# Expert masks applied by VectorE straight from PSUM, and gated query chunks added in pairs ahead of the transposes

**Profiler page.** One profiled execution on the slowest core, in us unless ns is written; L12 is line 12 of the kernel. 1 busy time (PEld: TensorE's weight loads), 2 busy tenths in 40 slices (PEclk: granted clock), 3 DMA queues, 4 the chain that ended last, 5 costly groups with the idle time before them and its releaser, 6 DMA issues.

```text
span 1574.6 us, 24691 instructions
## 1 busy us (share of the span) xinstructions
PE 1456.1 (92%) x9290; PEld 962.0 (61%) x9290; DVE 1068.1 (68%) x1948; ACT 557.8 (35%) x1230; POOL 915.5 (58%) x599
## 2 busy tenths in 40 slices
PE   4699899989999899989999899998999899998987
PEld 1487466756567465765567465774657655674566
DVE  6965777486865877577864868658775778557642
ACT  1321214631165213632155302642146311651064
POOL 0332566755756576637667557565676467664636
PEclk8799999999999999999999999999999999999998
DMA  9520311013110311003200211103110031000000
GB/s 313 179 88 1 81 43 46 1 33 83 27 35 1 87 27 34 29 8 81 54 35 1 69 46 27 35 2 87 27 61 1 16 98 29 28 1 7 1 1 8
DMA packets 35782, 72.13 MB, mean 46 GB/s; under 512 B 5857, under 2 KB 19378, under 8 KB 34002
## 3 DMA queue, kind: packets, MB, share of 16 engines
q1 hardware_dynamic: 33056, 61.93, 13.9%
q10 hardware_dynamic: 2610, 8.63, 1.5%
HBM read 59.60 MB, written 10.94 MB: 45 GB/s over the span
## 4 chain that ended last, share of the span: by engine, by line
PE 76%; DVE 11%; POOL 6%; ACT 3%; issue 3%; ACTq 1%; DMA 0%; SPq 0%; DVEq 0%; POOLq 0%
PE bank L1268 20%; PE bank L1314 8%; PE bank L1306 7%; PE bank L1329 7%; PE bank L1155 4%; PE bank L1282 4%; PE bank L1123 3%; PE bank L1100 2%; PE bank L1217 2%; PE bank L1206 2%; PE bank L1173 2%; POOL sel L742 2%; PE bank L1226 2%; PE bank L1162 2%; PE bank L1355 2%
## 5 line engine op out<-in xcount | busy, mean ns | idle before, releaser
L1268 PE MATMUL bank<-wqkv_s,x2T 128*128 128x512 f32 x960 | 465.7, 602 | 11.9 <-DVE oo L1754 8.4
L1754 DVE TENSOR_TENSOR yg<-bank,sg 128x512 f32<-128x512 f32 x336 | 220.3, 682 | 92.9 <-PE bank L1282 54.5
L1774 DVE TENSOR_REDUCE nmax<-bank 128x1 f32<-128x512 f32 x256 | 168.1, 680 | 165.9 <-PE bank L1306 165.1
L1268 PEld LDWEIGHTS bank<-wqkv_s,x2T 128*128 128x128 f32 x960 | 167.8, 192 | 153.1 <-issue 120.4
L565 POOL TENSOR_TENSOR yg<-oo,wins 128x1280 f32<-128x1280 f32 x56 | 140.0, 2520 | 152.9 <-DVE oo L1783 152.9
L877 ACT ACTIVATE pt<-bank 128x512 f32<-128x512 f32 x256 | 153.3, 599 | 155.7 <-PE bank L1314 154.9
L986 ACT ACTIVATE pr<-bank,nmax 128x512 f32<-128x512 f32 x256 | 175.3, 685 | 20.2 <-DVE nmax L1774 20.0
L1314 PE MATMUL bank<-ident,pr 128*128 128x128 f32 x1024 | 165.3, 284 | 4.2 <-ACT pr L986 4.2
L784 POOL TENSOR_TENSOR vv<-vv,yg 128x512 f32<-128x512 f32 x88 | 117.2, 1331 | 83.6 <-DVE yg L1754 76.3
L1306 PE MATMUL bank<-kT,qT 64*128 64x256 f32 x1024 | 145.2, 402 | 10.1 <-DVE yg L1754 8.9
L1314 PEld LDWEIGHTS bank<-ident,pr 128*128 128x128 f32 x1024 | 108.9, 140 | 73.9 <-issue 49.8
(11 more groups left out here) (256 smaller groups left out, 2335.9 us busy)
## 6 DMA issues: line engine op xcount, KB each, us to landing
vb<-v_scratch SPq DMA_DIRECT2D x32, 512.0 KB, 5.1
rb<-r_scratch SPq DMA_DIRECT2D x32, 512.0 KB, 6.6
rb<-pos_scratch SPq DMA_DIRECT2D x8, 1024.0 KB, 4.7
wqkv_s<-in_wqkv_dram ACTq DMA_DIRECT2D x1, 3840.0 KB, 14.5
xn<-xn_scratch SPq DMA_DIRECT2D x8, 256.0 KB, 4.9
xr<-in_x_dram SPq DMA_DIRECT2D x8, 256.0 KB, 9.9
v_scratch<-vb SPq DMA_DIRECT2D x8, 256.0 KB, 2.0
r_scratch<-rb SPq DMA_DIRECT2D x8, 256.0 KB, 2.0
```

The costliest lines, as they stand in the source:

```text
L1268: pe.matmul(bk[:, :], x2T[:, t * P:(t + 1) * P], wqkv_s[:, kind, e, :], start=True, stop=True)\
L1754: dve.tensor_tensor(gated(c).rearrange("p (h d) -> p h d", h=H), YB.bank(f"y{c}")[:, :].rearrange("p (h d) -> p h d", h=H), g5[:, t, 1 if ...
L1774: dve.tensor_reduce(nmax[:, a:a + 1], YB.bank(f"s{a}")[:, :], X, ALU.max, negate=True)\
```

**Timings so far.**

| | before |
|---|---|
| median of three launches | 1578.49 us |
| the profiled launch: its time / its span | 1576.47 us / 1574.6 us |
| TensorE matmul, busy | 1456.1 us (92%) |
| VectorE, busy | 1068.1 us (68%) |
| GpSimd, busy | 915.5 us (58%) |
| ScalarE, busy | 557.8 us (35%) |
| share of TensorE in the chain that ended last | 76% |
| share of VectorE / GpSimd in it | 11% / 6% |

**Task.**

```python
ss_g = sigmoid(x @ Ws) * ms                     # ms, md: masks of the 3 best of 5 experts, per head
sd_g = sigmoid(x @ Wd) * md
q = einsum('bthed,bthe->bhtd', q5, sd_g)        # a sum over the experts e
k = einsum('bthed,bthe->bhtd', k5, ss_g)
v = einsum('bthed,bthe->bhtd', v5, ss_g)
attn = softmax(einsum('bhid,bhjd->bhij', q * scale, k))
out = einsum('bhij,bhjd->bihd', attn, v)
o5 = einsum('bthd,dm->bthm', out, Wo).reshape(b, t, H, E, DIM)
return einsum('bthem,bthe->btm', o5, md)
```

**Change tried.** TAKES was empty and is now (2, 4): the gated query chunk 2 takes chunk 1 into it and chunk 4 takes chunk 3, by an addition on VectorE, and TensorE transposes chunks 0, 2 and 4 alone. At a turn, VectorE makes the masks times the reciprocal sums of a tile (128x40) and multiplies the turned output in PSUM by them, in two halves of 128x1280; the product with the reciprocals alone and GpSimd's mask products go. PLAN and FIRST, the orders of layer-0 stages, are changed in many places, of which a few are shown.

```diff
-TAKES = ()
+TAKES = (2, 4)
 TURNED = tuple(e for e in range(E) if e + 1 not in TAKES)
...
-    "POOL": ((-31, "dd"), (-13, "lerp"), (6, "lerp2"), (9, "kwe kv.0"), (17, "kv.1"), (21, "prod.0"),
-        (24, "prod.1 kv.2"), (54, "norm"), (67, "kv.3 prod.2 prod.3 gnsq"), (84, "gn3"), (96, "base")),
+    "POOL": ((-19, "dd lerp"), (6, "lerp2 kwe"), (19, "kv.0"), (39, "kv.1"), (61, "prod.0"),
+        (67, "prod.1 norm kv.2"), (82, "kv.3"), (84, "prod.2 prod.3"), (96, "gnsq gn3 base")),
...
+        winr = sb("winr", [P, 2, H * E])
...
 # GpSimd, l1_att
-                if r == 0 and 0 <= t < NT:
-                    gp.wait_ge(*TB.was_read(f"o{t}"))
...
-                    masked(gp, t, 0, zm_ready)
-                    if t + 1 < NT:
-                        masked(gp, t, 1, zm_ready)
...
                         if part == 0:
-                            gp.wait_ge(zm_ready, at(zm_ready) + 2 * t + 2)
+                            gp.wait_ge(*TB.was_read(f"o{t}"))
...
 # VectorE, l1_turn
-                if t >= 1:
-                    dve.wait_ge(zm_ready, at(zm_ready) + 2 * t)
+                wr = winr[:, t % 2, :].rearrange("p (h e) -> p h e", h=H)
+                dve.tensor_tensor(wr, wins[:, :].rearrange("p (t h e) -> p t h e", t=NT, h=H)[:, t],
+                                  rden[:, hs].unsqueeze(2).broadcast_to((P, H, E)), ALU.mult).then_inc(zw_s, 1)
+                dve.wait_ge(zw_s, at(zw_s) + t + 1)
                 dve.wait_ge(*TB.filled(f"o{t}"))
-                dve.tensor_tensor(oo[:, 0, :].rearrange("p (h d) -> p h d", h=H),
-                                  TB.bank(f"o{t}")[:, :].rearrange("p (h d) -> p h d", h=H),
-                                  rden[:, hs].unsqueeze(2).broadcast_to((P, H, DH)), ALU.mult).then_inc(t_dve, 1)
-                if t + 1 == NT:
-
-                    dve.wait_ge(*TB.was_read(f"o{t}"))
+                if t == 0:
+                    dve.wait_ge(*TB.filled(f"q{NT - 1}"))
+                    dve.wait_ge(sum_add, at(sum_add) + adds_before(NCHUNK))
+                else:
                     dve.wait_ge(*TB.filled(f"z{t - 1}"))
-                    masked(dve, t, 1, zm_dve)
+                for half in range(2):
+                    h4 = slice(half * HALF, (half + 1) * HALF)
+                    dve.tensor_tensor(
+                        yg[:, :].rearrange("p (h e d) -> p h e d", h=H, e=E)[:, h4],
+                        TB.bank(f"o{t}")[:, :].rearrange("p (h d) -> p h d", h=H)[:, h4].unsqueeze(2).broadcast_to((P, HALF, E, DH)),
+                        wr[:, h4].unsqueeze(3).broadcast_to((P, HALF, E, DH)), ALU.mult)                       .then_inc(t_dve if half else zm_ready, 1)
```

More of the change, by code:

```diff
@@ L49 @@
 PLAN = {
-    "SP": ((-127, "load"), (0, "vre kwe loadx wsum.0 wsum.1 wsum.3")),
-    "ACT": ((-4, "tanh lerp"), (1, "vre lerp2 kwe ge"), (12, "gqe gke"), (15, "smalle axe.0 axe.1 axe.2 axe.3"),
[14 rows of a table removed]
+    "SP": ((-127, "load"), (0, "loadx vre wsum.0 wsum.1 wsum.3 kwe")),
+    "ACT": ((-4, "tanh lerp"), (1, "vre lerp2 kwe ge gqe gke smalle"), (15, "axe.0 axe.1"), (45, "axe.2"),
[15 rows of a table added]
 }
@@ L433, in layers @@
         sum_add = ssem("sum_add", 2 * NT * (E - 1)); q_add = ssem("q_add", NT * len(TAKES)); max_done = ssem("max_done", NATT); rden_s = ssem("rden_s", NT)
-        tr_part = ssem("tr_part", NT * (len(TURNED) - 1)); half_add = ssem("half_add", 4 * (NT - 1)); zm_dve = ssem("zm_dve", 1); pv_done = ssem("pv_done", NATT // 2)
-        zm_ready = ssem("zm_ready", 2 * NT - 1); zt_done = ssem("zt_done", NT)
+        tr_part = ssem("tr_part", NT * (len(TURNED) - 1)); half_add = ssem("half_add", 4 * (NT - 1)); zw_s = ssem("zw_s", NT); pv_done = ssem("pv_done", NATT // 2)
+        zm_ready = ssem("zm_ready", NT); zt_done = ssem("zt_done", NT)
         p_units = [(f"xT{b}", "act") for b in range(B)]
@@ L559, in newton_step @@
                                      op0=ALU.add, op1=ALU.mult).then_inc(sem_, 1)
[L561 to L568, removed]
         def run(stages, names):
@@ L786, in l1_att @@
             def l1_att(a):
-                t, r = divmod(a - M_LAG, H)
-                if r == 0 and 0 <= t < NT:
-                    gp.wait_ge(*TB.was_read(f"o{t}"))
[L791 to L794, removed]
-                    masked(gp, t, 0, zm_ready)
-                    if t + 1 < NT:
-                        masked(gp, t, 1, zm_ready)
                 for part in range(3):
@@ L1347, in l1_z @@
                 for h in range(n):
[L1348 to L1351, removed]
+                    if t + 1 == NT and h % HALF == 0:
+                        pe.wait_ge(*((zm_ready, at(zm_ready) + t + 1) if h == 0 else TB.was_read(f"o{t}")))
                     for c in range(3):
                         w = min(P, E * DH - c * P)
-                        k = (h + (HALF if t + 1 == NT else 0)) % H * E * DH + c * P
+                        k = h * E * DH + c * P
                         mm = pe.matmul(bk[0:w, c * P:(c + 1) * P], yg[:, k:k + w], ident[:, :], is_transpose=True,
@@ L1779, in l1_turn @@
                 dve.wait_ge(rden_s, at(rden_s) + t + 1)
-                if t >= 1:
-                    dve.wait_ge(zm_ready, at(zm_ready) + 2 * t)
-                dve.wait_ge(*TB.filled(f"o{t}"))
-                dve.tensor_tensor(oo[:, 0, :].rearrange("p (h d) -> p h d", h=H),
-                                  TB.bank(f"o{t}")[:, :].rearrange("p (h d) -> p h d", h=H),
-                                  rden[:, hs].unsqueeze(2).broadcast_to((P, H, DH)), ALU.mult).then_inc(t_dve, 1)
-                if t + 1 == NT:
-                    dve.wait_ge(*TB.was_read(f"o{t}"))
-                    dve.wait_ge(*TB.filled(f"z{t - 1}"))
-                    masked(dve, t, 1, zm_dve)
+                if t == 0:
+                    dve.wait_ge(wins_ready, at(wins_ready) + 1)
+                if t >= 2:
+                    dve.wait_ge(*TB.was_read(f"o{t - 2}"))
+                wr = winr[:, t % 2, :].rearrange("p (h e) -> p h e", h=H)
+                dve.tensor_tensor(wr, wins[:, :].rearrange("p (t h e) -> p t h e", t=NT, h=H)[:, t],
+                                  rden[:, hs].unsqueeze(2).broadcast_to((P, H, E)), ALU.mult).then_inc(zw_s, 1)
+                dve.wait_ge(zw_s, at(zw_s) + t + 1)
+                dve.wait_ge(*TB.filled(f"o{t}"))
+                if t == 0:
+                    dve.wait_ge(*TB.filled(f"q{NT - 1}"))
+                    dve.wait_ge(sum_add, at(sum_add) + adds_before(NCHUNK))
+                else:
+                    dve.wait_ge(*TB.filled(f"z{t - 1}"))
+                for half in range(2):
[4 more added lines that the diff above has]
+                        wr[:, h4].unsqueeze(3).broadcast_to((P, HALF, E, DH)), ALU.mult)                       .then_inc(t_dve if half else zm_ready, 1)
             def l1_fin(t):
```

**Outcome.** Change in run time: -2.5%.

The changed kernel took 1539.36 us (median of four launches, 1537.29 to 1540.72) against 1579.05 us for the kernel before beside it: ratio 0.9751, 95% interval 0.9729 to 0.9773, 39.7 us faster. The profiled launch took 1540.44 us with a span of 1538.6 us.

The account below looks back on a forecast made before the run. The prediction took the kernel to be bound by TensorE, with unequal margin by stage. Its terms: 1578 - 20 (transposes) + 10 (later score maxima) - 4 (last tile), layer-0 order zero, giving 1564 us, range 1538 to 1590.

Parts of the forecast that it names:

- the term for the masks: At the turns, mask products move from GpSimd to VectorE: 10 us lost to later score maxima, 4 us back at last tile.
- the zero for the order: Layer-0 stages: replanning them (PLAN and FIRST) was put at zero effect on the time.
- The load of VectorE in the chunk stage: Chunk stage: VectorE busy 55.47 of 70 us before; with the additions 61.0 us of work in 65.2 us, 94%.
- The additions were put at 692 ns: Chunk stage: 8 VectorE additions a batch at about 692 ns, priced from a product of the same shape, 5.5 us.
- The transposes' net gain: Chunk stage: 256 removed transposes worth up to 38.8 us; in-order waits eat about half, leaving 20 us in all.
- 0.3 us a turn: At the turns: the score maximum behind comes 2.5 us later, mostly absorbed by VectorE's waits; charged 10 us in all.
- They mostly ran beside the path: GpSimd's 56 mask products of 2520 ns, 140.0 us, were said to lie mostly off the path.
- The strongest way to the other side: VectorE limits the chunk stage, transposes gain nothing, 32 turns each delay softmax 1 us: about 1606 us; slower given 0.15.

**Why the prediction was wrong.**

The forecast was 1564 us; 1539.36 was measured. The direction held, and the size was off: 39.7 us gained where 15 were forecast. That the time lies just inside the stated range of 1538 to 1590 us is luck: the term for the masks had the wrong sign, and the zero for the order held only for the order by itself.

The main cause of the outcome is a combination: the new order moves layer-0 work of VectorE and GpSimd out of the chunk stage, where leaving out transposes then pays, and into the score stage, where taking the masks off GpSimd then pays. The new order of layer-0 stages alone changed nothing (ratio 1.0000). The other two parts of the change in the old order made the kernel slower, 1626.67 us, ratio 1.0275. All three together gave 0.9751. So the order is worth nothing without the two parts and about 83 us with them (2.75% and 2.49% of 1579).

**"The replanned layer-0 stages I put at zero"** is the step that failed. As a term by itself it was right to 0.2%. It was wrong to leave the other terms as they were: the trace of the kernel before prices them in the old order, where the other two parts cost 43 us and the prediction's same terms forecast a gain of 14 us. The plan of the kernel showed layer 0's third scan go from position 36 to 82 on VectorE, and its softmax stages from 35-56 to 62-74; the chunk stage ends at about 61, so all of these left it. The windows of a batch show the room made: with the order alone VectorE's work in the chunk stage fell from 73.6 to 62.9 us, and its work in the score stage rose from 37.8 to 52.7 us; GpSimd's went from 60.8 to 49.4 us in the first and from 46.2 to 57.3 us in the second.

**The load of VectorE in the chunk stage was read from a window cut short.** 55.5 us of 70 was taken for the stage; the whole stage is 92.7 us with 73.6 us of VectorE's work and 88.8 us of TensorE's, which is not busy throughout. The share of VectorE is 79% in both, but the additions of a whole batch were set against the short window: 61.0 of 65.2 us, 94%, where the whole stage gives 79.1 of 87.9, 90%. This error made the forecast more careful and not less. The additions were put at 692 ns and 5.5 us a batch; here the size was missed. With the additions alone in the old order they took 1399 ns each, VectorE's work in the stage rose by 10.9 us, the stage went from 92.7 to 95.6 us at full granted clock (99.0 us in a batch where the clock was 0.97) although 32 transposes had left it, and the kernel was 0.73% slower.

**The transposes' net gain, forecast at 20 us,** was 24 us in the new order (ratio 0.9846 with the order and the additions, 1.0000 with the order alone). That number was good, for an order in which VectorE has the room; in the old order the same term was a loss of 12 us.

**The masks, forecast at a cost of 6 us net,** were wrong in both orders. In the old order they cost 32 us (ratio 1.0202 alone). The forecast saw the score maximum come later and charged 0.3 us a turn. With the masks alone in the old order a score stage with three turns grew by 3.1 us at full clock, 1 us a turn, and ScalarE's wait for the maxima rose from 20.0 to 55.4 us over the launch. What the forecast did not see is that the PSUM bank of the turned output, which the output projection and the transposes of the next heads need, is held for 2.89 us in place of 0.69: TensorE waited 20.3 us in nine waits ahead of the projection and 3.1 us ahead of the transposes. Behind such waits the granted clock fell as well (0.98 over most of these score stages, for 1.00 before), worth another 1.5 us a batch. How the 32 us divide between the late maxima and the held bank was not separated. In the new order they gained 14 us, since there GpSimd's mask products lay on the path: with the order alone, two of them and the folds behind them took 10.1 of the 13.6 us in a row that the chain of waits spent on GpSimd in one batch, and with the masks on VectorE too the chain of that stage has no GpSimd piece left. "They mostly ran beside the path" was true of the old order only. A second return came on VectorE itself. Between the order alone and the order with the masks, VectorE gained 114.7 us of new instructions and lost 33.9 us of old ones, 80.8 us net, but its busy time rose only from 1099.0 to 1136.7 us: its remaining instructions took 43 us less, the scans the largest part (107.0 to 92.2 us), with GpSimd's mask products no longer beside them.

**The strongest way to the other side, 1606 us,** had VectorE the limit in the chunk stage, so that the transposes gain nothing, and each turn holding the softmax up by 1 us. That is the direction that the old order took, 1626.67 us, some 20 us further, as the additions cost time there and TensorE waited for the bank. What the prediction lacked was the sight that the new order decides which of the two happens.

What stays open: the order was moved as a whole. Which of its moves makes the room (the third scan, the softmax stages, or GpSimd's products that moved with them) was not separated, nor how much of the additions' harm in the old order is load and how much is GpSimd beside them; that the median addition fell from 1336 ns in the old order to 693 ns in the new one, both with the masks left on GpSimd, says that the second part is not small. That the contention shortened the path, and not only VectorE's busy time, is argued and not isolated.

**What to carry to other kernels.**

A trace prices an edit in the schedule that it was taken in. Where a diff also moves stages, first count each engine's work stage by stage over whole stages under the new order, and price the other parts there: here the same two parts cost 43 us in one order of the stages and gained 39 us in the other. When an engine takes over a product that reads PSUM directly, count how long it holds the bank and who needs that bank next, besides how long it takes.

**What the runs showed of the hardware.**

VectorE's additions, with two inputs in SBUF, took longer beside GpSimd instructions; its products with one input in PSUM did not. Line by line, minimum, median and maximum in ns: first the additions and the gate products (one input in PSUM) of the kernel with the additions alone in the old order, then the mask products (one input in PSUM) of the changed kernel.

```profile
L1763 DVE TENSOR_TENSOR yg<-yg x64: 691/1336/3014, 174.3 to 1515.4; 128x512 f32<-128x512 f32 x64
```

```profile
L1754 DVE TENSOR_TENSOR yg<-bank,sg x336: 654/680/693, 163.5 to 1521.6; 128x512 f32<-128x512 f32 x168
```

```profile
L1777 DVE TENSOR_TENSOR yg<-bank,winr x64: 1478/1486/1493, 268.7 to 1527.9; 128x1280 f32<-128x1280 f32 x64
```

The same addition of 512 columns took between 0.69 and 3.01 us. By the timeline, the 21 of the 64 that had no GpSimd instruction beside them took 0.69 us each, and all that took longer had one. About half of the gate products ran wholly beside GpSimd instructions, and none of those in the row took more than 0.69 us. The mask products lie within 15 ns of each other, but few of them had a GpSimd instruction beside them. The Trainium skill, "SBUF — State Buffer", section "Who interferes with whom", has a VectorE instruction with two SBUF inputs contend with a GpSimd instruction that reads SBUF, and one with at most one SBUF input, outside the 2-port modes, stay clear of it. The trace agrees. GpSimd needed 2520 ns for the 128x1280 mask product from SBUF in the kernel before, and VectorE 1486 ns for it from PSUM in the changed one.
